# Feed-forward and expert stages in one block, with f16 parts of their weights made in the first stage

### What does this kernel compute?

```python
def _L0_attn_ref(x, ...):                 # called on layernorm(x)
    x = x + gated_delta_net(rms_norm(x), Wq, Wk, Wv, Wb, Wa, A_log, dt_bias, Wg, o_norm_w, Wo)
    m = rms_norm(x)
    y = jnp.square(jax.nn.relu(m @ W_fc)) @ W_proj         # W_fc 128x512, W_proj 512x128
    return x + y

def _L0_ffn_ref(tokens, gate_w, expert_w, expert_b, combine_w):
    probs = jax.nn.softmax(jnp.einsum('bsh,eh->bse', tokens, gate_w), axis=-1)
    top2_w, top2_idx = jax.lax.top_k(probs, 2)
    expert_out = jax.nn.silu(jnp.einsum('nh,edh->ned', flat, expert_w) + expert_b[None, :, :])
    gathered = jnp.take_along_axis(expert_out, flat_idx[:, :, None], axis=1)
    mixed = jnp.sum(gathered * flat_w[:, :, None], axis=1)
    return jnp.einsum('bsh,dh->bsd', mixed.reshape(B, S, H), combine_w)

x = x + _L0_attn_ref(_layernorm(x), ...)
x = x + _L0_ffn_ref(_layernorm(x), ...)
```

### What was edited?

The third and fourth stage become one block without a barrier between them. Their weights are loaded in the first stage behind the projection weights, scaled by the inverse root of their sums of squares like those, and split into f16 parts there (the bias into three bf16 parts); six sums of squares instead of four are made by ScalarE, and VectorE does two steps of the decays ahead of the wait for the sums. In the feed-forward stage ScalarE makes the high f16 part of `tT` with a second copy and GpSimd the low part; both are stored side by side in the space of the one f32 tensor and are used as they come by the expert matmuls. `route(0)` moves into the last rounds of the feed-forward loop. Scales are undone in ReLU, SiLU and the logits' copy.

```diff
...
+        wfh, wfl = (sb(n, [P, DFF], F16) for n in ("wfh", "wfl"))
+        ewh, ewl = (sb(n, [P, NE * P], F16) for n in ("ewh", "ewl"))
+        wpj = sb("wpj", [P, NF, P])
+        gwT, cwT = sb("gwT", [P, NE]), sb("cwT", [P, P])
+        bpart, pick = sb("bpart", [P, NE * P], BF), sb("pick", [P, P], BF)
...
@@ -184,10 +192,17 @@
                     sp.dma_start(dst, src).then_inc(sem("w_in"), 16)
                 sp.dma_start(wo[:].rearrange("p (h n) -> p h n", h=H),
                              Wo.rearrange("(h p) n -> p h n", p=P)).then_inc(sem("w_in"), 16)
+                sp.dma_start(ews.rearrange("p (e h) -> p e h", e=NE), expert_w.rearrange("e d h -> d e h")).then_inc(sem("cd_in"), 16)
+                sp.dma_start(wfc, W_fc).then_inc(sem("cd_in"), 16)
+                sp.dma_start(cws, combine_w).then_inc(sem("cd_in"), 16)
+                sp.dma_start(gws[0:NE, :], gate_w).then_inc(sem("cd_in"), 16)
+                sp.dma_start(brow[0:R2 + 1, :], expert_b.rearrange("(a e) d -> a (e d)", a=1).broadcast_to([R2 + 1, NE * P])
+                             ).then_inc(sem("cd_in"), 16)
+                sp.dma_start(wpj[:], W_proj.rearrange("(j p) n -> p j n", p=P)).then_inc(sem("wpj_in"), 16)
 
                 sp.wait_ge(sem("arow_ready"), 1)
                 sp.dma_start(al_d.rearrange("(r p) i -> p r i", p=P), arow).then_inc(sem("al_out"), 16)
-                for name, v in (("al_out", 16), ("w_in", 80)):
+                for name, v in (("al_out", 16), ("w_in", 80), ("wpj_in", 16)):
                     sp.wait_ge(sem(name), v)
...
@@ -258,13 +277,23 @@
                 pool.wait_ge(sem("small_in"), 80)
 
                 pool.wait_ge(sem("wss_ready"), 2)
-                g.tensor_tensor(wscale, wss, mhalf[:, 0:5], ALU.pow).then_inc(sem("wscale"), 1)
+                g.tensor_tensor(wscale, wss, mhalf[:, 0:7], ALU.pow).then_inc(sem("wscale"), 1)
                 pool.wait_ge(sem("wscale"), 1)
-                step(g.tensor_tensor(wun[:], wss[:, 0:4], wscale[:, 0:4], ALU.mult))
+                step(g.tensor_tensor(wun[:], wss[:, 0:6], wscale[:, 0:6], ALU.mult))
                 step(g.tensor_tensor(wun[:], wun[:], hinv, ALU.mult))
-                step(g.tensor_tensor(unscale, wss[:, 4:5], wscale[:, 4:5], ALU.mult))
+                g.tensor_tensor(bsc, wscale[:, 5:6], hsc, ALU.mult).then_inc(sem("bsc"), 1)
+                step(g.tensor_tensor(unscale, wss[:, 6:7], wscale[:, 6:7], ALU.mult))
                 step(g.tensor_tensor(krt[:], krt[:], unscale.broadcast_to([P, H]), ALU.mult))
                 g.tensor_tensor(kinv[:], kinv[:], unscale.broadcast_to([P, H]), ALU.mult).then_inc(sem("unscale"), 1)
+                pool.wait_ge(sem("es_high"), 1)
+                g.tensor_tensor(ewl[:], es, ewh[:], ALU.subtract).then_inc(sem("cd_low"), 1)
+                pool.wait_ge(sem("fc_high"), 1)
+                g.tensor_tensor(wfl[:], wfc, wfh[:], ALU.subtract).then_inc(sem("cd_low"), 1)
+                pool.wait_ge(sem("cd_low"), 2)
+                for i, r in enumerate((R1, R2)):
+                    pool.wait_ge(sem("b_part"), i + 1)
+                    g.tensor_tensor(brow[r:R2 + 1, :], brow[r:R2 + 1, :], bpart[r:R2 + 1, :], ALU.subtract).then_inc(sem("b_rest"), 1)
+                    pool.wait_ge(sem("b_rest"), i + 1)
                 for i in range(4):
                     pool.wait_ge(sem("w_high"), i + 1)
                     g.tensor_tensor(wl[i][:], wraw[i], wh[i][:], ALU.subtract).then_inc(sem("w_low"), 1)
@@ -328,13 +357,12 @@
                 v.tensor_scalar(wo[:], wo[:], onw[:, 0:1], None, ALU.mult).then_inc(sem("wo_scaled"), 1)
 
 
-                dve.wait_ge(sem("wss_made"), 1)
-                v.tensor_scalar(wss[:, 0:4], bank[7][:, 0:4], WSC ** -2, 1e-30, ALU.mult, ALU.add).then_inc(sem("wss_ready"), 1)
-                v.tensor_scalar(wss[:, 4:5], bank[7][:, 2:3], D / VSC, 1e-30, ALU.mult, ALU.add).then_inc(sem("wss_ready"), 1)
-
                 dve.wait_ge(sem("z_ready"), NG)
                 link(v.tensor_tensor(v3(za), z[:, :, 0:H], dtb.rearrange("p (a h) -> p a h", a=1).broadcast_to([P, T, H]), ALU.add))
                 v.scalar_tensor_tensor(nz, za, -1.0, za, ALU.mult, ALU.min).then_inc(sem("nz_ready"), 1)
+                dve.wait_ge(sem("wss_made"), 1)
+                v.tensor_scalar(wss[:, 0:6], bank[7][:, 0:6], WSC ** -2, 1e-30, ALU.mult, ALU.add).then_inc(sem("wss_ready"), 1)
+                v.tensor_scalar(wss[:, 6:7], bank[7][:, 2:3], D / VSC, 1e-30, ALU.mult, ALU.add).then_inc(sem("wss_ready"), 1)
                 dve.wait_ge(sem("ez_ready"), 1)
                 dve.wait_ge(sem("alog"), 1)
                 link(v.tensor_scalar(den, ez, 2.0, None, ALU.add))
@@ -402,18 +430,41 @@
                 for i in range(4):
                     wait(act, sem("w_rows"), i)
                     a.activation(wsq, wraw[i], ACT.Square, accum_out=wss[:, i:i + 1]).then_inc(sem("w_rows"), 1)
+                act.wait_ge(sem("cd_in"), 80)
+                for i, w in ((4, wfc), (5, ews)):
+                    act.wait_ge(sem("w_rows"), i)
+                    a.activation(wsq[:, 0:w.shape[1]], w, ACT.Square, accum_out=wss[:, i:i + 1]).then_inc(sem("w_rows"), 1)
                 act.wait_ge(sem("nz_ready"), 1)
                 a.activation(ez, nz, ACT.Exp).then_inc(sem("ez_ready"), 1)
                 act.wait_ge(sem("alog"), 1)
                 a.activation(v3(eb), z[:, :, H:2 * H], ACT.Exp, scale=-1.0).then_inc(sem("ez_ready"), 1)
+                act.wait_ge(sem("wscale"), 1)
+                for f in range(2):
+                    act.wait_ge(sem("cd_T"), f + 1)
+                    a.activation(es[:, f * BANK:(f + 1) * BANK], bank[2 + f][:, :], ACT.Copy, scale=wscale[:, 5:6]).then_inc(sem("es_made"), 1)
+                a.activation(wfc, wfc, ACT.Copy, scale=wscale[:, 4:5]).then_inc(sem("fc_scaled"), 1)
+                act.wait_ge(sem("es_made"), 2)
+                a.copy(ewh[:], es).then_inc(sem("es_high"), 1)
+                act.wait_ge(sem("fc_scaled"), 1)
+                a.copy(wfh[:], wfc).then_inc(sem("fc_high"), 1)
+                act.wait_ge(sem("bsc"), 1)
+                a.activation(brow[0:R2 + 1, :], brow[0:R2 + 1, :], ACT.Copy, scale=bsc[0:R2 + 1, :]).then_inc(sem("b_scaled"), 1)
+                act.wait_ge(sem("cd_T"), 3)
+                a.copy(cwT[:], bank[6][:, 0:P]).then_inc(sem("cd_small"), 1)
+                a.copy(gwT[:], bank[6][:, P:P + NE]).then_inc(sem("cd_small"), 1)
+                act.wait_ge(sem("b_scaled"), 1)
+                a.copy(bpart[0:R2 + 1, :], brow[0:R2 + 1, :]).then_inc(sem("b_part"), 1)
                 act.wait_ge(sem("g_ready"), 1)
                 a.activation(al, nz, ACT.Exp).then_inc(sem("alpha"), 1)
-                act.wait_ge(sem("wscale"), 1)
+                act.wait_ge(sem("b_rest"), 1)
+                a.copy(bpart[R1:R2 + 1, :], brow[R1:R2 + 1, :]).then_inc(sem("b_part"), 1)
                 for i in range(4):
                     a.activation(wraw[i], wraw[i], ACT.Copy, scale=wscale[:, i:i + 1]).then_inc(sem("w_scaled"), 1)
                     act.wait_ge(sem("w_scaled"), i + 1)
                     a.copy(wh[i][:], wraw[i]).then_inc(sem("w_high"), 1)
-                a.activation(vscale[:], wscale[:, 4:5], ACT.Copy).then_inc(sem("vscale"), 1)
+                act.wait_ge(sem("b_rest"), 2)
+                a.copy(bpart[R2:R2 + 1, :], brow[R2:R2 + 1, :]).then_inc(sem("b_part"), 1)
+                a.activation(vscale[:], wscale[:, 6:7], ACT.Copy).then_inc(sem("vscale"), 1)
                 act.wait_ge(sem("vscale"), 1)
                 for n in ("hT_out00", "hT_out01", "hT_out10", "hT_out11"):
                     act.wait_ge(sem(n), 8 * NSTEP)
@@ -443,9 +494,17 @@
                             make_z(g - 1, k if f else 1 - k, 1 - f)
                 groups(pe, body, 0, NSTEP)
                 make_z(NG - 1, 1, 1)
-                pe.wait_ge(sem("w_rows"), 4)
+                pe.wait_ge(sem("cd_in"), 80)
+                for f in range(2):
+                    for j in range(GRP):
+                        e = f * GRP + j
+                        ins = nc.tensor.transpose(bank[2 + f][:, j * P:j * P + P], ews[:, e * P:e * P + P], ident[:])
+                    ins.then_inc(sem("cd_T"), 1)
+                nc.tensor.transpose(bank[6][:, 0:P], cws, ident[:])
+                nc.tensor.transpose(bank[6][:, P:P + NE], gws[0:NE, :], ident[0:NE, 0:NE]).then_inc(sem("cd_T"), 1)
+                pe.wait_ge(sem("w_rows"), 6)
                 pe.wait_ge(sem("const_all"), 1)
-                nc.tensor.matmul(bank[7][:, 0:4], ones, wss[:, 0:4], start=True, stop=True).then_inc(sem("wss_made"), 1)
+                nc.tensor.matmul(bank[7][:, 0:6], ones, wss[:, 0:6], start=True, stop=True).then_inc(sem("wss_made"), 1)
                 pe.wait_ge(sem("alpha"), 1)
                 for r in range(NR):
                     ins = nc.tensor.transpose(bank[0][:, r * P:r * P + P], al[:, r * P:r * P + P], ident[:])
...
@@ -1366,15 +1425,34 @@
```

(152 more changed lines are left out.)

291 lines of the change are left out of this document (75 added, 216 removed).

### What does the profiler show before the change?

The page is one execution under the profiler, slowest core; times in us unless marked ns, Lnnn a source line. Parts: engine busy times, 40 slices in busy tenths (PEclk is TensorE's granted clock), DMA queues, the critical chain, the costliest instruction groups (busy, mean ns, idle before and its releaser), DMA issues. The chain is left out here.

```text
span 2448.8 us, 71122 instructions
## 1 busy us (share of the span) xinstructions
PE 2226.8 (91%) x24726; PEld 1905.7 (78%) x24726; DVE 1825.5 (75%) x3535; ACT 1555.2 (64%) x3182; POOL 1869.2 (76%) x1659
## 2 busy tenths in 40 slices
PE   6289999999999999999999999999999985983787
PEld 6168888888888888888888888888888875872454
DVE  7557777777777777777777777777777764665987
ACT  2367777777777777777767777777777743552343
POOL 5378888888888888888888888888888853322575
PEclk9999999999999999999999999999999997996898
DMA  6000000000000100000000000100000002331121
GB/s 181 25 22 26 24 24 24 24 24 24 24 24 25 33 25 24 24 24 24 24 24 24 24 24 28 31 24 24 24 24 24 23 8 74 110 99 40 57 72 56
DMA packets 117090, 88.93 MB, mean 36 GB/s; under 512 B 6601, under 2 KB 108113, under 8 KB 117042
## 3 DMA queue, kind: packets, MB, share of 16 engines
q1 hardware_dynamic: 108434, 84.12, 11.3%
q10 hardware_dynamic: 8448, 4.20, 0.6%
q0 software_dynamic: 160, 0.02, 0.0%
HBM read 67.07 MB, written 21.23 MB: 36 GB/s over the span
## 5 line engine op out<-in xcount | busy, mean ns | idle before, releaser
L609 PE MATMUL bank<-arena 128*128 128x128 f32 (+1 forms) x7168 | 934.6, 275 | 2.1 <-ACT arena L845 0.8
L609 PEld LDWEIGHTS bank<-arena 128*128 128x128 f32 (+1 forms) x7168 | 806.8, 178 | 19.9 <-DVE arena L1061 1.2
L845 ACT ACTIVATE arena<-bank 128x512 f32<-128x512 f32 (+1 forms) x768 | 422.8, 595 | 264.8 <-PE bank L640 184.8
L845 ACT ACTIVATE arena<-bank,wun 128x512 f32<-128x512 f32 x512 | 345.8, 689 | 30.7 <-POOL arena L1264 26.7
L1128 DVE TENSOR_TENSOR arena<-bank,mask 128x512 f16<-128x512 f32 x256 | 177.0, 692 | 151.0 <-PE bank L631 148.7
L631 PEld LDWEIGHTS bank<-arena 128*128 128x128 f16 x5632 | 234.0, 98 | 58.7 <-issue 2.4
L631 PE MATMUL bank<-arena 128*128 128x64 f16 x5632 | 259.0, 193 | 2.8 <-ACT arena L845 2.1
L640 PE MATMUL bank<-ident,arena 128*128 128x128 f32 x1536 | 226.3, 278 | 37.0 <-ACT arena L845 17.8
L640 PEld LDWEIGHTS bank<-ident,arena 128*128 128x128 f32 x1536 | 173.4, 142 | 54.9 <-issue 22.4
L1614 POOL TENSOR_TENSOR arena<-arena 128x1024 f32<-128x1024 f32 x64 | 124.8, 1964 | 104.8 <-ACT arena L1722 100.2
L935 ACT CAST Tp<-bank 128x64 f16<-128x64 f32 x384 | 82.6, 215 | 192.4 <-PE bank L676 192.4
(11 more groups left out here) (283 smaller groups left out, 5589.6 us busy)
## 6 DMA issues: line engine op xcount, KB each, us to landing
alb<-scratch_al SPq DMA_DIRECT2D x64, 512.0 KB, 3.9
arena<-in_L_attn_x SPq DMA_DIRECT2D x8, 512.0 KB, 3.9
scratch_hT<-arena ACTq DMA_DIRECT2D x16, 256.0 KB, 3.0
hT<-scratch_hT SPq DMA_DIRECT2D x64, 64.0 KB, 3.6
xt<-in_L_attn_x SPq DMA_DIRECT2D x64, 64.0 KB, 1.8
scratch_xp<-xpt SPq DMA_DIRECT2D x64, 64.0 KB, 1.6
arena<-in_L_attn_x SPq DMA_DIRECT2D x16, 256.0 KB, 3.0
arena<-scratch_xp SPq DMA_DIRECT2D x16, 256.0 KB, 3.4
```

Source lines behind the costliest of these rows:

```text
L609: ins = mm(ps(name, f)[:, j * P:j * P + P], lhs(h), rhs(h), start=(j == 0), stop=(j == HH - 1), skip_group_check=True)
L845: a_.activation(hh(dst, f), ps(name, f), func, scale=scale).then_inc(read(name), 1)
```

### What were the times without the change?

| | |
|---|---|
| Time, median of 3 runs | 2446.97 us (2446.6 to 2449.59) |
| Profiled execution: its own time, span | 2450.52 us, 2448.8 us |
| Busy share: TensorE, VectorE, ScalarE, GpSimd | 91%, 75%, 64%, 76% |
| First stage | to about 98 us |
| Feed-forward stage | 2034 to 2206 us |
| Expert stage | 2207 to 2449 us |

### What did the forecast say?

No single engine was taken to limit the last two stages from end to end, and nothing ran between them. The terms -27 -37 +6 -2 +8 = -52 gave 2395 us, between 2373 and 2418.

### Faster or slower?

Faster: a run takes 2.5% less time than it did.

The changed kernel takes 2387.3 us (median of 4, 2386.0 to 2388.68) against 2447.51 us (median of 4): a ratio of 0.9753, 95% interval 0.9736 to 0.977, 60 us less. The profiled execution has a span of 2385.0 us against 2448.8.

A forecast was written before the change was run, and what follows sets the result against it.

The forecast's parts named there:

- the new group: Expert stage: a group of tiles takes 9.3 us, 2.5 us less, saving 37 us over 15 groups.
- VectorE's floor: Expert stage: with the token parts and the wait for token loads gone, VectorE needs 8.6 us a group.
- Six us given back at the end of the loop: Expert stage: stalls in issue at the loop's end cost some 6 us of the groups' saving.
- the two expert terms: Expert stage: 37 us saved over 15 groups, and some 6 us given back for stalls in issue.
- Between the stages: Feed-forward end to first expert matmul: without the bias load, the first matmul comes near 2210, saving 27 us.
- The first stage: Two more sums and the bias load ahead of them push VectorE's decay chain, with GpSimd's subtractions beside it: 8 us charged.
- The feed-forward stage: Starts 2 us sooner without its own weight loads; new copies on ScalarE and GpSimd should fit in idle time.
- The slower case: Bias load delays first stage 20 us, copies slow each feed-forward and expert group over 2 us: about 2455 us; chance 0.02.

### Why was the prediction right, and where its terms were off?

**The outcome.** 2395 us was forecast, between 2373 and 2418, and 2387.3 was measured, 60 us under the kernel before. The main cause of the 60 us is the expert stage's group of four tiles, which fell from 11.83 to 8.27 us because VectorE no longer makes the two parts of the tokens there, behind a load that the residual of an earlier group had released. Shown by the two runs on either side: with those two operations and the load ahead of them put back, all else of the change in place, the kernel took 2446.7 us, the time of before (ratio 0.9992, 0.9983 to 1.0002); with only those parts moved to the feed-forward stage, everything else as before, it took 2409.8, 39 us less. From the first expert matmul to the last residual 50.3 us were saved: 40.5 of them come with the parts moved alone, and the other 10 with f16 in place of fp32r (9.3 where only that was changed).

**Why two operations of 2.2 us were worth more than 2.2.** In the kernel before VectorE split the tokens of the next group behind a token load, and TensorE could not start the group until then. SyncE issued that load only behind the residual of an earlier group, so residual, load (3.67 us), cast, subtraction, two reductions and the next residual made a closed cycle. Of 83 us in the steady stretch TensorE waited 12.7 us for VectorE's subtraction, VectorE 8.6 us for token loads, and the granted clock was 0.92. After the change TensorE was busy for 75.00 of 75 us at a clock of 1.00. VectorE's busy time in those 83 us is 10.5 us a group; so, as an estimate, issuing the load earlier would by itself have saved at most 1.3 of the 11.83 us. No run changed the place of the load alone. The two operations were also slow where they stood: VectorE's f32 subtraction took 0.69 us while GpSimd was idle and 2.27 beside GpSimd's products. The Trainium skill's GPSIMD Engine Reference (Specifications) says that GpSimd shares its SBUF interfaces with VectorE, with contention for instructions that have two SBUF inputs or run in a 2-port mode. The trace agrees with both durations, as the subtraction has two SBUF inputs.

**The step that was mis-sized: the new group.** The forecast took 9.3 us for a group, 9 of TensorE's work in it, and so 37 us over 15 groups. The group took 8.27, which is 53 us by the same count. The 9 us was read from fp32r matmuls at 0.94 us for four, eight times. In f16 four follow each other in 0.87, and with the transposes (0.44) and the combination (0.89) the group comes to 8.27. In fp32r a group that TensorE alone paces took 8.81 us. So about half of the 1.03 us is the data type, and the rest is what the forecast had added on top. With fp32r parts in the otherwise unchanged new kernel a group took 9.1 us and the kernel 2399.9 us, 12.6 us more: the forecast had priced something near that kernel, not the f16 one. The forecast also put VectorE's floor at 8.6 us a group, and the group came in below it. It had added up durations, while on VectorE one operation starts before the last has ended: in the changed kernel two reductions take 3.71 us from start to start and the residual 0.60, which makes 8.0 a group. On the weights the Trainium skill, TensorE: Matmul & The Clock Gate (Weight-path perf modes), states that fast weight load applies to 128 weights of a type other than FP32; the weight loads took 0.10 us in f16 and 0.20 in fp32r, as if fp32r counted as FP32 there.

**Six us given back at the end of the loop.** From the first expert matmul to the last residual 50.3 us were saved, 3 less than the 53 of the groups. The term was twice too large. Together the two expert terms said 31 us and 50 were measured.

**Between the stages.** 27 us were forecast, with the load of the bias as the cause; 24.9 were measured. The mechanism was right: with the barrier put back and the weights kept resident, the stretch from the last sum `x1` to the first expert matmul grew by 2.4 us only and the kernel took 2389.1 us. What the forecast left out is that the first routing (the table of expert weights for the tiles 0 to 7), moved into the last rounds of the loop, stands ahead of the last normalization on VectorE: 5 us on the path. With the routing one round later the first expert matmul came 3.4 us sooner after the last `x1`; the whole time, 2384.5 us, is 2.8 lower, with overlapping intervals. Why the bias load was so long: its destination has 97 partitions, and the trace has it at 19.82 us for 388 KB, where 512 KB to 128 partitions landed in 5 to 11. The Trainium skill, DMA: Bandwidth & Descriptors (Why a DMA increments its semaphore by 16 and not by 1), says that a hardware-issued DMA uses the largest number of engines up to 16 that divides the slowest dimension; 97 is prime, so by it one engine carries all. The durations agree, and in the changed kernel the sixteen DMA engines had a busy share of 0.07 from 60.0 to 61.4 us, about one of them, while this load was still outstanding; but no run changed the number of rows.

**The first stage.** 8 us were charged, 9.7 measured. The chain for the decays ended 8.4 us later (88.83 instead of 80.44 for the exponential behind it). 4.0 us of this stood already at its first operation behind the weights' sums (71.64 against 67.65), and the rest is in operations beside GpSimd's new subtractions: one took 2.23 us instead of 0.43, six others 6.96 together instead of 4.33. The last 1.2 us came in the scans behind the exponential, 8.27 instead of 7.03. The detail was partly wrong. The bias load made TensorE wait until 66.60, but the sums came late for another reason first: ScalarE waited 5.11 us for an earlier store of its own, whose median time to landing had risen from 3.0 to 6.9 us with the new loads in the queues, and two more sums then took 1.9 us. The store and the bias load may be one cause: in the last 1.4 us of ScalarE's wait about one DMA engine was busy, and the store may have waited behind the bias load there. No run separated these.

**The feed-forward stage.** It started 3.5 us sooner, not 2, counted from the second stage's first load. Of this 2.5 us lie between the second stage's last sum and the first square, and 1.0 in the second stage's loop, which the change leaves alone. That the second copy on ScalarE and the subtraction on GpSimd fit in idle time was right: alone they left the stage at 155.9 us against 155.5. But the stage still took 4.9 us more in the changed kernel, and 162.0 us with those two taken out again, so these two are not the cause. The forecast did not see it. Two things in the traces go with it: the ReLU, which now has its scale from an SBUF column, takes 0.69 us instead of 0.60 on a path on which TensorE waits for ScalarE, and the granted clock over the stage was 0.93 instead of 0.96 (0.91 where it took 162.0). Of the sixteen projections (the matmuls with W_proj) three took about 5.46 us instead of 3.84, where before it was one; it was one also where the stage took 155.9 us, and four where it took 162.0. Two more of them are 3.2 of the 4.9 us. Why the clock was lower there no run shows. The Trainium skill, ScalarE: Activation LUTs (What ACT_TABLE_LOAD costs), gives about 93 ns for each such operand, and the two means are 90 ns apart. Neither was changed alone.

**The sum.** Forecast -27 -37 +6 -2 +8 = -52. Measured, in the same order: -25, -53 +3, -3.5, +9.7, and +4.9 for the feed-forward stage that had no term: -64 in the span of the profiled executions, -60 in the medians. The range held, but that the total came within 8 us is in part luck: the expert terms were 19 us too small, and the feed-forward stage, the first stage and the stretch between the stages took back 9 of these beyond the forecast. The slower case that the forecast named does not add up to its 2455 us either: 12 us more in the first stage and 2 us in each of 31 groups, on top of 2395, are about 2469. Neither came: the first stage lost 9.7 us in all, and an expert group gained 3.6.

### What carries over to other kernels?

Before pricing an operation that leaves a saturated engine, find which engine sets the pace next and price that one in the form that it will have, its data type included: here f16 instead of fp32r took 0.07 us off four matmuls and halved the token loads, and together that was 12.6 us of the kernel. Look also at what releases a load in a loop: an engine that issues loads in program order can tie a load to a wait that it does not need. Work moved to a stage with idle engines was free (155.9 us against 155.5), and the same work in the loop was worth 39 us. The resident weights and the single block together saved 25 us between the stages and gave it all back in the first stage (9.7), the feed-forward stage (6.5) and a slower split with f16 output (9.9): with the token parts on VectorE nothing was left of them, so such a set of changes should be timed in parts.

### What was not expected of the hardware?

- VectorE's cast and subtraction took longer to f16 than to fp32r in the same place of the same loop: 1.10 and 1.95 us against 0.88 and 1.43 on average. A group took 12.4 us there instead of 11.83. Both operations run beside GpSimd's products; whether the format or their new place in time beside these does it was not tried.
- A barrier between two blocks of five engine programs added 2.4 us to the stretch between the stages; the medians are 1.8 us apart, within their spread.
